# A mixer step on VectorE and ScalarE, its last operations in another order

### What does this kernel compute?

```python
def wkv6(r, k, v, w, u):          # per head of 64 channels
    def step(S, inp):
        rt, kt, vt, dt = inp      # dt = exp(w_t)
        kv = vt[..., :, None] * kt[..., None, :]
        yt = jnp.einsum('bnj,bnij->bni', rt, S + uu[..., None, :] * kv)
        S = S * dt[..., None, :] + kv
        return (S, yt)
...
h = _layernorm(x, axis=-1) * (1 + ca) + sa
x = x + ga * _L0_attn_ref(h, ...)
h = _layernorm(x, axis=-1) * (1 + cb) + sb
...                               # the experts, on xf = h
rms = jnp.sqrt(jnp.mean(xf * xf, axis=-1, keepdims=True) + EPS)
xn = xf / rms * norm_weight
logits = xn @ router_weight.T + router_bias
probs = jax.nn.softmax(logits, axis=-1)
...
```

### What was edited?

On VectorE, level 64's doubling goes ahead of the offset of the second norm; the states go ahead of level 1's doubling; the scaling of the mean squares (`msr`) goes behind level 1's merge, just ahead of the token table that needs what GpSimd makes of it. On ScalarE, the next row's low-rank rows are doubled (`hs`, `twice_done`) ahead of the squares of `h2`. No operation is added or left out.

```diff
--- before.py
+++ after.py
@@ -1156,28 +1156,21 @@
                     last.then_inc(mv_done.sem, 1)
                     need(dve, mv_done, old)
                     nc.vector.tensor_scalar_add(var[:, :], mv[:, :, 1], LN_EPS).then_inc(var_done.sem, 1)
-                if old:
-                    need(dve, rstd_done, old)
-                    nc.vector.scalar_tensor_tensor(out=off[:, :], in0=mv[:, :, 0], scalar=-1.0, in1=rstd[:, :],
-                                                   op0=ALU.mult, op1=ALU.mult).then_inc(off_done.sem, 1)
                 if mid:
                     lv.wait_filled(dve, mid, "r64_1")
                     need(dve, s_step, mid, back=1)
                     lv.wait_drained(dve, mid, "KV", back=1)
                     double(mid, 64)
                 if old:
+                    need(dve, rstd_done, old)
+                    nc.vector.scalar_tensor_tensor(out=off[:, :], in0=mv[:, :, 0], scalar=-1.0, in1=rstd[:, :],
+                                                   op0=ALU.mult, op1=ALU.mult).then_inc(off_done.sem, 1)
+                if old:
                     need(dve, xh_done, old)
 
                     need(dve, tok_done, old, back=1)
                     nc.vector.tensor_tensor(h2[:, :, :], xh[:, :, :], mb[:, old.odd, CB:CB + 1, :].to_broadcast([P, NC, C]),
                                             ALU.mult).then_inc(h2a_done.sem, 1)
-                if old:
-                    need(dve, ms_done, old)
-                    nc.vector.tensor_scalar(msr[:, :], ms[:, :], 1.0 / C, RMS_EPS, ALU.mult, ALU.add)\
-                      .then_inc(msr_done.sem, 1)
-                if cur:
-                    pj.wait_filled(dve, cur, "lv1_1")
-                    double(cur, 1)
                 if mid:
                     lv.wait_filled(dve, mid, "KV")
                     kv = lv.tile("KV")[:, 0:3 * CT * HD].rearrange("p (n c i) -> p n c i", n=3, c=CT)
@@ -1193,8 +1186,15 @@
                             last.then_inc(s_step.sem, 1)
                     lv.drain(last, "KV")
                 if cur:
+                    pj.wait_filled(dve, cur, "lv1_1")
+                    double(cur, 1)
+                if cur:
                     need(dve, acc_zero, cur)
                     merge(cur, "lv1_", 1)
+                if old:
+                    need(dve, ms_done, old)
+                    nc.vector.tensor_scalar(msr[:, :], ms[:, :], 1.0 / C, RMS_EPS, ALU.mult, ALU.add)\
+                      .then_inc(msr_done.sem, 1)
                 if old:
                     need(dve, rr_done, old)
                     need_dma(dve, tbl_out, old, back=2)
@@ -1366,15 +1366,15 @@
                     for c in range(CT):
                         lv.wait_filled(act, mid, f"KT{c}")
                         lv.drain(nc.scalar.activation(KGt[:, c, :], lv.tile(f"KT{c}")[:, 0:3 * P], ACT.Copy), f"KT{c}")
+                if nxt:
+                    need(act, H_in, nxt)
+                    nc.scalar.activation(hs[2 * LR:P, :, :].bitcast(F32R), hs[0:2 * LR, :, :], ACT.Copy)\
+                      .then_inc(twice_done.sem, 1)
                 if old:
                     need(act, h2_done, old)
                     for q in range(NC):
                         last = nc.scalar.activation(xh[:, q, :], h2[:, q, :], ACT.Square, accum_out=ms[:, q:q + 1])
                     last.then_inc(ms_done.sem, 1)
-                if nxt:
-                    need(act, H_in, nxt)
-                    nc.scalar.activation(hs[2 * LR:P, :, :].bitcast(F32R), hs[0:2 * LR, :, :], ACT.Copy)\
-                      .then_inc(twice_done.sem, 1)
                 if mid:
                     tl.wait_drained(act, mid, "RB1", back=1)
                     tl.wait_filled(act, mid, "SS", back=1)
```

### What does the profiler show before the change?

How to read it: one execution, slowest core, us unless ns; L and a number is a source line. 1 busy time by engine, 2 the same in 40 slices (tenths; PEclk the granted TensorE clock), 3 DMA queues, 4 the chain that set the end, 5 groups by cost and what they waited for, 6 DMA issues and landing times. The chain is left out here.

```text
span 3375.7 us, 89028 instructions
## 1 busy us (share of the span) xinstructions
PE 2591.1 (77%) x36484; PEld 1908.1 (57%) x36484; DVE 2204.5 (65%) x4343; ACT 1148.7 (34%) x2117; POOL 1353.8 (40%) x1105
## 2 busy tenths in 40 slices
PE   5563687888788888888888887862119999999998
PEld 2221355555555555555555555552118898888987
DVE  5553456666666666666666666655947778787785
ACT  4552243534434344443544435331002112121121
POOL 3564333433333333343333333311004655656555
PEclk8887789989888988888989889875559999999999
DMA  4777312222122221212212122114072544535343
GB/s 152 222 213 210 82 41 79 62 65 76 54 73 62 77 64 54 80 54 79 62 55 85 51 77 62 62 58 67 0 78 65 116 103 105 113 85 121 96 102 51
DMA packets 221795, 288.18 MB, mean 85 GB/s; under 512 B 50481, under 2 KB 170241, under 8 KB 219297
## 3 DMA queue, kind: packets, MB, share of 16 engines
q1 hardware_dynamic: 192800, 231.74, 24.8%
q0 software_dynamic: 28672, 51.46, 7.9%
HBM read 165.51 MB, written 107.15 MB: 81 GB/s over the span
## 5 line engine op out<-in xcount | busy, mean ns | idle before, releaser
L1223 POOL TENSOR_TENSOR x<-tt,hpm 128x512 f32<-128x512 f32 x320 | 384.5, 1228 | 817.2 <-DVE tt L1015 817.2
L1871 ACT ACTIVATE logits<-xb,b 128x512 f32<-128x512 f32 x256 | 168.2, 687 | 637.3 <-PE xb L1728 506.4
L1053 DVE TENSOR_TENSOR KG<-KG,full 128x512 f32<-128x512 f32 x192 | 151.3, 788 | 224.5 <-PE lv L758 124.9
L1745 PE MATMUL xb<-w_high,h_high 128*128 128x256 f32 x1024 | 292.2, 285 | 0.0
L1745 PE MATMUL xb<-w_high,h_low 128*128 128x256 f32 x1024 | 289.7, 283 | 0.0
L1745 PE MATMUL xb<-w_low,h_high 128*128 128x256 f32 x1024 | 289.7, 283 | 0.0
L131 POOL TENSOR_TENSOR w_low<-w,w_high 128x2048 fp32r<-128x2048 f32 x32 | 155.6, 4864 | 271.0 <-DVE w_high L127 260.4
L1015 DVE SCALAR_TENSOR_TENSOR tt<-pj,col,bam 128x512 f32<-128x512 f32 x320 | 222.1, 743 | 46.2 <-PE pj L721 45.5
L758 PE MATMUL lv<-RF,KG 64*32 64x32 f32 x16384 | 179.8, 207 | 93.5 <-issue 55.5
L758 PEld LDWEIGHTS lv<-RF,KG 64*32 64x32 f32 x16384 | 160.6, 110 | 148.5 <-issue 146.8
L1906 POOL DMA_INDIRECT out_dram<-out_rows,token x128 | 217.2, 1697 | 63.2 <-issue 37.2
(11 more groups left out here) (243 smaller groups left out, 5974.8 us busy)
## 6 DMA issues: line engine op xcount, KB each, us to landing
hs<-scratch_loT SPq DMA_DIRECT2D x32, 640.0 KB, 6.1
scratch_table<-tbl SPq DMA_DIRECT2D x32, 544.0 KB, 4.3
x<-in_x_dram SPq DMA_DIRECT2D x32, 512.0 KB, 5.2
scratch_hT<-hp SPq DMA_DIRECT2D x32, 512.0 KB, 5.8
hpm<-scratch_hT SPq DMA_DIRECT2D x32, 512.0 KB, 3.8
xm_in<-in_x_dram SPq DMA_DIRECT2D x32, 512.0 KB, 3.9
mb<-scratch_mod SPq DMA_DIRECT2D x32, 512.0 KB, 4.9
scratch_table<-mb SPq DMA_DIRECT2D x32, 512.0 KB
```

Source lines behind the costliest of these rows:

```text
L1053: nc.vector.tensor_tensor(K4[:, :, 0, :], K4[:, :, 0, :], f2[:, :, 1:2].to_broadcast([P, n, L]), ALU.mult)
L1223: nc.gpsimd.tensor_tensor(x5[:, slot, c, :], tt[:, (2 * s + c) % T_RING, :], hp[:, row.odd, c, 1:T + 1], ALU.add).then_inc(x5_done.sem, 1)
L1745: last = nc.tensor.matmul(xb.tile(f"Y{j}")[:, (k % 2) * C:(k % 2 + 1) * C], h[:, f, k * P:(k + 1) * P].bitcast(F32R), w[:, f, :].bitcast(F ...
L1871: xb.drain(nc.scalar.activation(h_raw[:, f // 2 % 2, f % 2, :], xb.tile(f"H{g}{f}")[:, 0:TB], ACT.Gelu, bias=b1[:, mid.odd, f:f + 1]), f"H ...
```

### How long did it take before?

| what | value |
|---|---|
| median of three runs | 3369.28 us (3353.55 to 3378.5) |
| profiled execution, its own time | 3377.46 us |
| its span in the trace | 3375.7 us |
| TensorE busy (matmul) | 2591.1 us, 77% of the span |
| VectorE busy | 2204.5 us, 65% |
| ScalarE busy | 1148.7 us, 34% |
| GpSimd busy | 1353.8 us, 40% |
| 400 to 2290 us (within the mixer): TensorE, VectorE, ScalarE, GpSimd busy | 1540.33, 1236.26, 811.20, 664.41 us of 1890 |
| granted TensorE clock in that stretch | 0.89 of full speed |

### Faster or slower?

Change in run time: +1.4%.

| | before | after |
|---|---|---|
| median of four runs | 3363.72 us (3353.55 to 3378.5) | 3412.6 us (3405.93 to 3421.38) |
| ratio | 1 | 1.0141 (95% interval 1.0101 to 1.0181) |
| span of the profiled execution | 3375.7 us | 3406.1 us |

What follows compares the result with a forecast made beforehand. The next step's blends were taken to follow VectorE's token table, which needs GpSimd's reciprocal root. Table 12 to 15 us and turns 13 us gained, 9 us charged for idle: about -17 us, so 3352 us, range 3325 to 3385.

Steps and rivals of the forecast that it cites:

- an earlier table: End of mixer steps, VectorE: token table starts near 1209.7 instead of 1210.19, 0.5 us in some 30 steps, 12 to 15 us gained.
- a gain at the turn of the loop: Every second step: TensorE turns early, half of VectorE's 2.01 us wait counted as recovered, 1 us in 13 turns, 13 us.
- the offset: Second norm on VectorE: level 64's doubling ahead of the offset is worth within 0.4 us either way.
- a charge for TensorE's idle time: TensorE's idle stretch moves to just before the next step's critical products: 0.3 us a step charged, 9 us lost.
- the forecast's route to a slower kernel: GpSimd's subtraction holds the offset, delaying the table: 0.8 us lost a step, 3395 us; slower by over 1% given 0.1.

### Why was the prediction wrong?

The prediction said 3352 us, 3325 to 3385, and most likely within 1%. The kernel took 3412.6 us against 3363.72, a ratio of 1.0141. A loss of over 1% had been given a chance of 0.1. The forecast added up four terms: an earlier table, a gain at the turn of the loop, the offset, and a charge for TensorE's idle time.

The kernel became slower because the slow stretch of TensorE's clock moved onto the products that open a step: they took 7.96 us a step instead of 6.85. The step that failed most is the charge for this: 0.3 us a step because TensorE's idle stretch moves to just before the next step's first products, which then run slowly. The mechanism was named, though not the clock behind it, and its size was wrong. No working was given for the 0.3 us; the row that it was read beside, state products of 2.67 us behind an idle stretch, stands against 1.53 us for the same products in other steps of that trace, a difference of 1.1 us.

Before the change TensorE idled 4.15 us ahead of the state products in the steps that close no turn, and these products took 1.97 us a step on average against 1.54 after. There it cost little, since the next step's blends follow the token table. With the states early, TensorE's idle falls ahead of the next step's opening products instead: token transposes, norm sums, logits and decay products. Between the state products and the transposes it idled 0.7 us before and 4.9 us after, and in the steps that close a turn 2.4 us before and 3.9 us after. The opening products are on the path, since VectorE reads the logits and the next level of scores right behind them.

In one of the two longest turns of the kernel after, TensorE idled 2.43 us, worked for 5.8 us, idled 2.85 us, and then ran at 0.50 of full clock for at least eight microseconds of solid work; the logits took 3.60 us there, against 2.09 us in a turn of the kernel before whose clock was 0.77 and then 1.00. Of 13 turn steps after the change, the eight whose logits took 3.6 us last 63.56 us on average, and the five whose logits took 2.0 to 2.1 us last 60.35, where those before the change last 60.40. The four groups together went from 6.85 to 7.96 us a step, 1.1 us where 0.3 was charged.

That the lower clock in the opening products is the main cause of the measured loss, changed kernels show too. With the kernel after and useless matmuls in TensorE's idle time, the same wait for the reciprocal root in place, the groups took 5.71 us and the ratio was 1.0025, although the useless matmuls also moved some of TensorE's stalls. And with the mean squares back at their old place, so that the root was hidden, the ratio was 1.0099 while the states came 12.1 us behind the variance; once level 1's doubling went ahead of the states too, so that they came at 13.8 us, it was 1.0034, with the table at nearly the same time in both and the first blend no earlier. The Trainium skill, page "TensorE: Matmul & The Clock Gate", section "Loop structure matters more than you think", says that whether matmuls stay warm is set by the loop nest, and that a long wait between them makes the next ones run cold; the trace agrees as far as the products behind two waits of 2.43 and 2.85 us ran at 0.50, but the waits alone do not decide it: behind waits of 2.15 and 2.71 us in another turn of the same kernel the logits took 1.96 us.

The second step that failed is the turn of the loop, which does two steps a turn: 1 us was counted as gained per turn because TensorE would arrive early. TensorE's loss at the turn did not go away by arriving early: it was 1.70 us in the turn that the forecast had read and 1.70 to 3.00 us in the turns of the kernel before, and it is 2.60 to 3.04 us in those of the kernel after. And a second stall of TensorE, about 2.1 us ahead of the last scores of level 1 in 11 of the 13 turn steps before and 12 of 13 after, had been hidden in the wait for the states. With that wait gone it delays the key-value product, the states (11.8 us in turn steps, 9.5 in others) and the table. The first blend of the next step came at 18.43 instead of 18.55 us: a gain of 0.1 us, not 1. The stall was in the trace of the kernel before, but the step that the forecast was read from was one of the two without it.

What held, in the steps without a turn, is the chain on VectorE. The forecast put the table only 0.5 us earlier, because the reciprocal root on GpSimd, placed last, lies bare behind level 1's merge; in those steps it came 0.25 us earlier, and the next step opened 0.3 us earlier. In the turn steps the table came 1.5 us later, which the forecast did not have. So 4 us of earlier states bought little: level 1's doubling, its merge and then the bare root come between them and the table. The bare root was also the largest gain that the order had left lying, as far as was tried: with the scaling of the mean squares ahead of the merge instead of behind it, the wait for the root fell from 33.0 to 2.3 us between 680 and 2290 us, and the kernel took 0.9953 of the time of the kernel before.

The offset behind level 64's doubling was said to be worth 0.4 us either way. It cost 0.2 to 0.4 us a step, and putting it back alone gave 1.0125 instead of 1.0141, intervals that overlap. So the forecast's route to a slower kernel, the offset held up by GpSimd for 0.8 us a step, named the wrong cause.

With the measured sizes put in, the forecast's sum would have been an estimated 27 us of loss: 1.1 us in 30 steps, less 0.3 us in 15 steps and 0.1 us at 13 turns. The profiled spans differ by 30.4 us.

What stays open: why TensorE's slow stretch begins and ends where it does in a given step (in the steps of the kernel after that close no turn it idled 4.9 us, and yet their logits took 2.0 to 2.3 us), what TensorE's stalls without a releaser are, and how much of the gain of the kernel with the mean squares ahead of the merge came by way of the clock.

### What carries over to other kernels?

Before a wait of TensorE is taken away, look at what follows the place where it will idle instead: here an idle stretch in front of products that nothing soon waited for was cheap, and in front of the products that open the next step it cost 1.1 us a step. Work that starts a round trip to another engine should stand ahead of something that can hide it, not last. In a loop of two steps a turn, read both kinds of step and several turns before summing, since TensorE's stalls of some 2 us stood in only some of them.

### What did the runs show of the hardware?

A VectorE instruction on 128x8 elements took 1.00 us when it started beside GpSimd's subtraction (`bam` in the rows), and the offset behind it 0.15 us. In the kernel before, the offset itself stood there and took 1.00 us (median), and the 128x8 instruction, later, 0.15 us. In both kernels the held instruction ended about 0.02 us behind the first of GpSimd's two subtractions, on average. From the timeline of the kernel after:

```profile
1936.20 1.00 DVE L1055 TENSOR_TENSOR full<-full 128x8 f32<-128x8 f32 x1
1937.12 0.15 DVE L1166 SCALAR_TENSOR_TENSOR off<-mv,rstd 128x4 f32<-128x4 f32 x1
```

```profile
1935.92 2.25 POOL L1253 TENSOR_TENSOR bam<-hpm 128x512 f32<-128x512 f32 x2
```

The wait went to whichever of the two came first, so putting other work ahead of the offset did not shorten the way to it: it ended 2.3 us behind the variance before and 2.6 us after. The Trainium skill, page "SBUF — State Buffer", section "SBUF: two separate sides", states that VectorE and GpSimd share a pair of ports as an exclusive lock, which a VectorE instruction with two SBUF inputs needs against a GpSimd one that reads SBUF, and that the later one waits for the whole instruction of the other; the 1.00 us agrees.

With 22 useless matmuls added to each turn of the loop, TensorE stalled for 1.54 us inside a level of scores, waiting for nothing that the profile shows. Such a stall, of 1.4 to 2.1 us, stood at this place in 22 of 26 steps; without the added matmuls it stood there in the last of the 26 alone (1.43 us).
